# Indirect gathers of the edge attention without bound register and range check

### What is the reference?

```python
Q_h = (x @ Wq + bq).reshape(N, H, D)
K_h = (x @ Wk + bk).reshape(N, H, D)
V_h = (x @ Wv + bv).reshape(N, H, D)
E = (edge_attr @ We + be).reshape(-1, H, D)
score = K_h[src_idx] * Q_h[dst_idx] / sqrt(D) * E
score = exp(clip(score.sum(-1, keepdims=True), -5.0, 5.0))
msg = V_h[src_idx] * score
wV = segment_sum(msg, dst_idx, N)
Z = segment_sum(score, dst_idx, N)
h_out = wV / (Z + 1e-06)
```

### What was edited?

The four indirect transfers of each step lose their bound: the register that held it is no longer set, and the indices are not compared with it.

```diff
-            last_node = pool.to_reg(NPAD - 1)
-
             def gather(i, s):
                 q = SLOTS * i + s
                 pool.wait_ge(src_ready, q + 1)
...
                 for k in range(Q4):
                     nc.gpsimd.indirect_dma_start(
                         out=kv[s][:, k, :], out_offset=None, in_=kv_dram,
-                        in_offset=bass.IndirectOffsetOnAxis(ap=src4[s][:, k:k + 1], axis=0),
-                        bounds_check=last_node, oob_is_err=True).then_inc(kv_landed[s], 16)
+                        in_offset=bass.IndirectOffsetOnAxis(ap=src4[s][:, k:k + 1], axis=0)).then_inc(kv_landed[s], 16)
```

### Where does the old version spend its time?

The page is one execution under the profiler, slowest core; times in us unless marked ns, Lnnn a source line. Parts: engine busy times, 40 slices in busy tenths (PEclk is TensorE's granted clock), DMA queues, the critical chain, the costliest instruction groups (busy, mean ns, idle before and its releaser), DMA issues. The chain is left out here.

```text
span 2988.7 us, 51293 instructions
## 1 busy us (share of the span) xinstructions
PE 2079.7 (70%) x15146; PEld 1792.4 (60%) x15146; DVE 1638.5 (55%) x3449; ACT 827.8 (28%) x2572; POOL 988.3 (33%) x864
## 2 busy tenths in 40 slices
PE   3777777774789999998944656656656656665663
PEld 1444444442569999986833656655555555665663
DVE  8998988885431112433243555555555555555566
ACT  5888888885110000112120110111011110111100
POOL 0122211220000000000005666666666666666661
PEclk9999999997799999998965676667766667766766
DMA  0455555446457777765614444444444444444441
GB/s 28 79 94 91 98 98 87 90 89 132 145 213 292 286 290 288 282 227 177 231 31 128 139 133 133 133 131 134 135 141 133 135 133 139 138 135 135 136 140 46
DMA packets 239556, 435.15 MB, mean 146 GB/s; under 512 B 141829, under 2 KB 158054, under 8 KB 229670
## 3 DMA queue, kind: packets, MB, share of 16 engines
q1 hardware_dynamic: 200610, 353.81, 41.5%
q0 software_dynamic: 38784, 79.48, 9.6%
HBM read 367.36 MB, written 65.83 MB: 145 GB/s over the span
## 5 line engine op out<-in xcount | busy, mean ns | idle before, releaser
L2078 POOL DMA_INDIRECT attention_windowed_vkv<-kv_dram,ttention_windowed_vsrc x808 | 862.3, 1067 | 484.3 <-issue 267.2
L2140 PE MATMUL attention_windowed_vps_s<-attention_windowed_hot,attention_windowed_vmsg 128*104 128x128 f32 x1616 | 327.7, 368 | 489.9 <-DVE attention_windowed_vmsg L2199 424.2
L2140 PEld LDWEIGHTS attention_windowed_vps_s<-attention_windowed_hot,attention_windowed_vmsg 128*104 128x104 f32 x1616 | 280.7, 242 | 513.6 <-DVE attention_windowed_vmsg L2199 329.1
L633 ACT ACTIVATE add_edges_hot_lo<-add_edges_hot_lo,add_edges_parts 128x128 bf16<-128x128 bf16 x1616 | 489.6, 387 | 102.0 <-DVE add_edges_hot_lo L740 102.0
L670 PE MATMUL add_edges_ps_pair<-add_edges_hot,add_edges_hot_lo 128*128 128x300 bf16 x2424 | 449.4, 295 | 0.0
L1064 PE MATMUL graph_layers_acc<-graph_layers_w_tab,graph_layers_g 125*96 125x125 f32 x3750 | 417.7, 269 | 0.0
L1064 PEld LDWEIGHTS graph_layers_acc<-graph_layers_w_tab,graph_layers_g 125*96 125x96 f32 x3750 | 406.6, 163 | 0.0
L2101 ACT ACTIVATE attention_windowed_vmsg<-ttention_windowed_vscore 128x32 f32<-128x32 f32 x202 | 46.3, 229 | 1219.3 <-DVE ttention_windowed_vscore L2195 837.1
L664 PE MATMUL add_edges_ps_pair<-add_edges_hot,add_edges_hot_lo 128*128 128x300 bf16 x808 | 241.4, 299 | 179.6 <-DVE add_edges_strip L763 143.1
L2189 DVE TENSOR_TENSOR attention_windowed_vprod<-attention_windowed_vkv,attention_windowed_vps_q 128x384 f32<-128x384 f32 x202 | 111.6, 552 | 443.0 <-DMA w_blocks<-add_edges_strip 235.1
L763 DVE TENSOR_TENSOR add_edges_strip<-add_edges_strip,add_edges_ps_pair 128x600 f32 x404 | 313.6, 776 | 48.1 <-DVE add_edges_strip L763 20.7
(11 more groups left out here) (219 smaller groups left out, 2166.9 us busy)
## 6 DMA issues: line engine op xcount, KB each, us to landing
graph_layers_w_tab<-w_blocks SPq DMA_DIRECT2D x75, 1562.5 KB
graph_layers_c_tab<-c_blocks SPq DMA_DIRECT2D x75, 800.0 KB, 4.4
attention_windowed_vdrow<-dstf_dram SPq DMA_DIRECT2D x202, 256.0 KB
w_blocks<-add_edges_strip SPq DMA_DIRECT2D x25, 1562.5 KB, 13.8
attention_windowed_vattr<-in_attr_T SPq DMA_DIRECT2D x202, 192.0 KB
c_blocks<-add_edges_counts SPq DMA_DIRECT2D x25, 800.0 KB, 3.3
attention_windowed_vkv<-kv_dram,ttention_windowed_vsrc POOLq DMA_INDIRECT x808
ttention_windowed_q_rows<-q_dram SPq DMA_DIRECT2D x202, 48.0 KB
```

Source lines behind the costliest of these rows:

```text
L633: done = nc.scalar.activation(hot_lo[s][:, 1 + part, j, :], hot_lo[s][:, 0, j, :], ACT.Copy, scale=parts[:, part, bass.ds(g * G + j, 1)])
L2078: nc.gpsimd.indirect_dma_start(out=kv[s][:, k, :], out_offset=None, in_=kv_dram, in_offset=bass.IndirectOffsetOnAxis(ap=src4[s][:, k:k + 1 ...
L2140: last = nc.tensor.matmul(ps_s[s % 2][:], msg[s][:, k, :], hot[s][:, k, :], start=k == 0, stop=k == Q4 - 1)
```

### How long did it take before?

| what | value |
|---|---|
| median of 3 runs | 2995.06 us (2980.92 to 2996.92) |
| profiled execution, its own time | 2990.68 us |
| its span in the trace | 2988.7 us |
| TensorE busy | 2079.7 us (70%) |
| VectorE busy | 1638.5 us (55%) |
| GpSimd busy | 988.3 us (33%), 862.3 us of it in the 808 indirect transfers |
| first and last gather start at | 1586.2 and 2931.0 us |
| mean granted TensorE clock | 0.818 |

### What happened to the run time?

Change in run time: +2.8%.

Without bound and check the kernel took 3073.48 us (median of 10 runs, 3067.28 to 3080.93) against 2991.32 us before (10 runs on the same chip, 2978.0 to 2998.9): 1.0285 times as long, 95% interval 1.0263 to 1.0308. The span of the profiled execution grew from 2988.7 to 3067.9 us.

What follows compares the result with a forecast made beforehand. The prediction took GpSimd's transfers to set the pace in roughly half of the attention stage: 808 x 0.03 = 24 us saved, about 12 us of it on the path, from 2995 to 2984 us, between 2935 and 3000.

Steps and rivals of the forecast that it cites:

- GpSimd comes nearest to filling a step and sets the pace in half of the stage: Attention stage: four transfers take 5.3 us of a 6.7 us step, so GpSimd sets the pace in roughly half.
- the check is a small part of a transfer, 0 to 0.05 us: In each of 808 gather transfers, the index comparison was taken to cost 0 to 0.05 us as likeliest.
- the half of the gain that I put on the path: Attention stage: of 24 us of GpSimd time saved, about 12 us was to shorten the kernel.
- the sum: Gathers: 808 transfers x 0.03 us = 24 us of GpSimd time, half on the path, about 12 us of 2995.
- The way to the other side: Attention stage: closer transfers lengthen TensorE's waits by 0.1 us in each of 202 steps, to 3015 us; slower: chance 0.07.
- crowded edge loads: Attention stage: transfers issued closer together crowd the same step's edge loads, lengthening TensorE's waits by 0.1 us a step.

### Why was the prediction wrong?

The main cause of the loss is the spacing of the transfers and not the lack of the check as such. Without the check a transfer starts 1.25 us after the one before it instead of 1.31 us, and the kernel took 3073 us, 1.0285 times as long. With the check left out and a write of GpSimd between the transfers, so that they started every 1.39 us, it took 2923 us on a chip where the kernel before took 2960 us, 0.9891 times as long; with the check kept and transfers every 1.38 us it took 2928 us there, 0.9883 times. One part stays open: without check at the old spacing of 1.31 us it was still 1.011 times as long (1.0059 to 1.0161).

- **That GpSimd comes nearest to filling a step and sets the pace in half of the stage: this is the step that failed.** It rested on reading VectorE's wait, which the profile names after a tile of an earlier stage, as a wait for the gathers. By the semaphores in the trace the gathered rows had landed a median of 12.7 us before VectorE used them, and the kernel with check took the same time (ratio 0.9992) when each gather had to wait for the message of three steps earlier instead of four, and so was issued later. VectorE waited for TensorE: in 134 of the 196 steps for which TensorE's signal is recorded it started within 0.1 us of that signal, and in 129 of them the signal came over 2 us after the start of the matmul that carries it. So a shorter transfer had nothing on the path to give.
- **That the check is a small part of a transfer, 0 to 0.05 us: nearly right.** It was 0.063 us of 1.012. That gave 51 us of GpSimd's time, and none of it reached the end; the half of the gain that I put on the path is the wrong term. (For 0.03 us the sum gives 2983 us, not the 2984 us stated.)
- **The way to the other side, closer transfers that lengthen TensorE's waits by 0.1 us a step, to 3015 us: the right direction, another form, too small.** The steps, from one first product of VectorE to the next, did not all grow a little. Those over 10 us went from 24 to 43, which costs 127 us, while the others shrank from 5.90 to 5.55 us. The reason given, crowded edge loads, is not in the trace: before and after these had landed at least 6.3 us before VectorE used them. The other side deserved far more than a chance of 0.07.

How closer transfers make more long steps, as far as the runs go: GpSimd issues its transfers in runs, mostly 12 without a pause, until it is four steps ahead. In a long stall, a step of over 10 us, TensorE's signal of finished products comes, in 42 of 43 cases without check and 22 of 24 with it, only at the end of such a run, up to 11.5 us late without check (with check once 17.1 us). In 40 of the 43 long stalls without check it comes in the pause behind the run, a median of 2.0 us after the last transfer's recorded end. By the Trainium skill (Perfetto Trace Analysis, "DMA Instruction — SWDGE (GPSIMD)") the profile's end of such a transfer is the end of making its descriptors, not of the data's move; the trace of the kernel after agrees, as the rows of a step landed a median of 1.46 us after its last transfer's recorded end. So the signals come about when the last rows have landed: in these 40 a median of 0.58 us after that. VectorE then needs about 4 us to its next message, for which GpSimd waits in turn: 6.57 us at 2317 us of the kernel after, and 6.5 us in the mean of the long stalls. In 32 other pauses of GpSimd without check the signal of the Q products had passed while transfers still ran, only the signal of the sums was left for the end, and GpSimd waited 3.3 us in the mean. With check, at 1.31 us, half of the long stalls (12 of 24) already end within 0.2 us of a transfer's recorded end, mostly the last of a run, and GpSimd's pause behind a run is then about 4.8 us.

That the runs of transfers hold the signals up is supported and not proven. When GpSimd waited after every fourth transfer for the rows to land, one of 201 signals was over 2 us late, and with transfers 3.39 us apart none; but both kernels also loaded TensorE less and had a lower granted clock, 0.55 and 0.61 in this stage against 0.68. When GpSimd was allowed to run one step less ahead, the release moved with it to the end of the second step ahead. On the other side, a wider spacing did not make late signals rarer: with transfers every 1.39 us and no check 130 of 193 were over 2 us late, and 11 of the 13 long stalls ended inside a run. Only the stalls of over 10 us became fewer. By the Trainium skill (Perfetto Trace Analysis, "Tensor Engine Instruction (MATMUL, LD_WEIGHTS)") a matmul's recorded end is an estimate, and its semaphore goes up when PSUM has acknowledged the writes; the trace agrees that the two are different things, since the signal came 0.43 us after the matmul's recorded start where nothing was wrong and up to 11.5 us after it in a stall of the kernel after. Whether the products or only their acknowledgement is late, and why the signal passes at one spacing more often than at another, stays open. TensorE's granted clock is no explanation: from the first to the last gather it was 0.68 before and after, and between 2000 and 2300 us 0.70 before and 0.69 after.

The two kernels in that stretch, before and then after (stretch, busy time and instructions of each engine, granted clock, share of the DMA engines, GB/s):

```profile
2000.00:2300.00 300.00, 176.13 (x1063) 169.73 (x1062) 162.24 (x360) 29.48 (x101) 191.71 (x180) 0.70 0.47 135
```

```profile
2000.00:2300.00 300.00, 180.36 (x1034) 173.71 (x1033) 155.98 (x345) 27.56 (x96) 172.34 (x173) 0.69 0.46 130
```

TensorE's matmuls and weight loads, the first two columns, are recorded as busier and are fewer; VectorE, ScalarE and GpSimd did less at nearly the same clock.

### What carries over to other kernels?

In this kernel an engine that ran ahead of its consumers gained nothing from being made faster, and it lost: here 6% less on each transfer cost 2.85%, and 0.06 us more between the starts of the checked transfers brought 1.2%. Before a wait is put down to the transfer that the profile names, look when that data landed: rows that lie ready for 12 us are not what a consumer waits for. And where two engines wait for each other around a ring of buffers, count the long steps, as a mean step of 7.1 us hides that 43 of 201 steps take 12.6 us and the others 5.55 us.

### What had not been expected

- Spreading the transfers over more time made the stage shorter, from 1344.8 us at a mean of 1.374 us to 1268.0 us at 1.422 us, with unchecked transfers.
- With a drain behind each indirect transfer GpSimd stood idle 2.37 us before the next one and a transfer started every 3.39 us, where transfers without it follow one another every 1.25 us. A write of 0.12 us behind a transfer cost nothing, since it lay in the gap of 0.30 us.
- With 16 landing signals a transfer and 135 GB/s on average nothing looked busy, the DMA engines at 0.47; none of the shares in the profile shows the stall.
- TensorE's signals were over 2 us late in two of three steps of the kernel before already, and as often in the two fastest kernels here.
